# Attention's output product and the first router's logits, each in four pieces

## The diff under test

`attn_out` takes a list of tiles, and is called at four steps of a group (two in group 1) with one tile (two) each, instead of at one step with all four; its semaphore now counts tiles. The four calls of `gates(0, ...)` move into group 6, at steps 0, 1, 2 and 7. On VectorE `add_attention` and `centre2` come behind the third Z of the group (in the last group behind the second), and the sums of squares (`squares2`) of a group move into the following group, or behind the last Z. On the queue of SyncE the transposing DMA of group 3 goes ahead of the last read of the staged projections.

```diff
--- before.py
+++ after.py
@@ -44,7 +44,7 @@
 PARTS = ((0, 0, 2), (1, 0, 3), (0, 1, 4), (1, 1, 5), (2, None, 6), (3, None, 6))
 EPS = 1e-5
 BY_PE = (NG - 1,)
-GATE_STEPS = (8 * (NG - 2) + 1, 8 * (NG - 2) + 6, 8 * (NG - 1) + 5, 8 * (NG - 1) + 6)
+GATE_STEPS = tuple(8 * (NG - 2) + t for t in (0, 1, 2, 7))
 EVEN = P // 16 * 16
 STAGE = 512
 OUT_BANK, LAST_BANK = 6, (7, 3)
@@ -324,8 +324,9 @@
                 read_back(g, 0)
                 if 4 <= g < NG - 1:
                     x2_turn(g - 4)
+            x2_turn(3)
             read_back(NG - 1, 1)
-            for g in range(3, NG - 1):
+            for g in range(4, NG - 1):
                 x2_turn(g)
             for g in range(NG - 1):
                 sp.wait_ge(res_done, g + 1)
@@ -504,15 +505,15 @@
                               start=(cj == 0), stop=(cj == 1))
                 last.then_inc(z_mm, 1)
 
-            def attn_out(g):
+            def attn_out(g, tiles):
                 pe.wait_ge(z_cp, 4 * g + 4)
-                for t in range(4):
+                for t in tiles:
                     for half in range(2):
                         for c in range(4):
                             q0, q1 = R * c, min(R * c + R, P)
                             last = mm(ps[q0:q1, 7, t * F:(t + 1) * F], ZS[:, g % 2, half, t * P + q0:t * P + q1],
                                       outW[:, half, :], start=(half == 0), stop=(half == 1))
-                last.then_inc(ao_mm, 1)
+                last.then_inc(ao_mm, len(tiles))
 
             def x2_transpose(g):
                 pe.wait_ge(x2s_done, g + 1)
@@ -553,6 +554,10 @@
                     last = nc.tensor.transpose(wt[:, b, 0:P], w16[:, 8 * r + b, :], ident16[0:P, 0:P])
                 last.then_inc(wt_mm, 1)
 
+            def out_steps(g):
+
+                return {1: (6, 7), NG - 2: (3, 4, 5, 6), NG - 1: (2, 3, 5, 6)}.get(g, (3, 5, 6, 7))
+
             x_transpose(0)
             for i in range(4):
                 y_part(i)
@@ -581,12 +586,13 @@
                 if t == (5 if g == 1 else 4) and 1 <= g < NG - 2:
                     y_project(g + 2, 1)
 
-                if t == (6 if g == 1 else 3) and g >= 1:
-                    if g + 2 < NG:
+                if g >= 1 and t in out_steps(g):
+                    first_tile = out_steps(g).index(t) * 4 // len(out_steps(g))
+                    if first_tile == 0 and g + 2 < NG:
                         pe.wait_ge(xt_cp, g + 3)
-                    else:
+                    elif first_tile == 0:
                         pe.wait_ge(h2_done, g - 1)
-                    attn_out(g - 1)
+                    attn_out(g - 1, range(first_tile, first_tile + 4 // len(out_steps(g))))
                 if n in GATE_STEPS:
                     i = GATE_STEPS.index(n)
                     gates(0, slice(4 * i, 4 * i + 4))
@@ -721,7 +727,7 @@
             for e in range(3):
                 layer1(0, e)
             pe.wait_ge(h2_done, NG - 1)
-            attn_out(NG - 1)
+            attn_out(NG - 1, range(4))
             for e in range(3, E + 1):
                 layer1(0, e)
             for g in range(NG + 1):
@@ -926,13 +932,13 @@
                 bb, half = unit_of[u]
                 dve.wait_ge(z_mm, 8 * g + 2 * u + 2)
                 if g >= 2:
-                    dve.wait_ge(ao_mm, g - 1)
+                    dve.wait_ge(ao_mm, 4 * g - 4)
                 v.tensor_copy(ZS[:, g % 2, half, bb * TB:(bb + 1) * TB],
                               ps[:, 4 + bb, half * TB:(half + 1) * TB]).then_inc(z_cp, 1)
 
             def add_attention(g):
                 rows = slice(4 * g, 4 * g + 4)
-                dve.wait_ge(ao_mm, g + 1)
+                dve.wait_ge(ao_mm, 4 * g + 4)
                 dve.wait_ge(mirrored, 2)
                 v.scalar_tensor_tensor(h2[:, rows, :], ps[0:P, 7, 0:4 * F].rearrange("p (t f) -> p t f", f=F), 0.0,
                                        tok[:, rows, :], ALU.max, ALU.add).then_inc(h2_done, 1)
@@ -1091,21 +1097,23 @@
                 z_take(g - 1, 3)
                 if g + 2 < NG:
                     x_take(g + 2)
-                if g == 2:
-                    squares2(0)
                 if g + 2 < NG:
                     y_take(g + 2, 0)
+                squares2(g - 2)
                 z_take(g, 0)
                 if g + 2 < NG:
                     y_take(g + 2, 1)
-                add_attention(g - 1)
-                centre2(g - 1)
                 z_take(g, 1)
                 if g == NG - 1:
                     gate_logits(0)
+                    add_attention(g - 1)
+                    centre2(g - 1)
                 z_take(g, 2)
-                squares2(g - 1)
+                if g < NG - 1:
+                    add_attention(g - 1)
+                    centre2(g - 1)
             z_take(NG - 1, 3)
+            squares2(NG - 2)
             gate_softmax(0)
             gate_scale(0)
```

## The computation

```python
def attn(q_input, Wq, Wk, Wv, Wo):              # 8 heads of 64
    qkt = jnp.einsum('bifh,bjfh->bijh', q, k)
    attn = jax.nn.sigmoid(qkt * SCALE)
    wv = jnp.einsum('bijh,bjfh->bifh', attn, v)
    out = jax.nn.relu(wv.reshape(b * s, f * h) @ Wo)
...
h = tokens(x)
h = h + attn(layernorm(h), Wq, Wk, Wv, Wo)
h = h + ffn(layernorm(h), ...)                  # gates = softmax(x @ gW + gb), top 2 of 4
```

## The kernel as it stood

| | before |
|---|---|
| time, median of 3 runs | 160.98 us (159.87 to 161.61) |
| the profiled execution: time | 159.91 us |
| the profiled execution: span | 158.1 us |
| mean granted clock of TensorE, of full speed | 0.978 |
| busy: TensorE, ScalarE, VectorE, GpSimd | 93%, 74%, 71%, 35% |
| share of the chain that ended last: TensorE, ScalarE, VectorE | 78%, 7%, 7% |

### Profiler output for the unedited kernel

The page is one execution under the profiler, slowest core; times in us unless marked ns, Lnnn a source line. Parts: engine busy times, 40 slices in busy tenths (PEclk is TensorE's granted clock), DMA queues, the critical chain, the costliest instruction groups (busy, mean ns, idle before and its releaser), DMA issues.

```text
span 158.1 us, 6710 instructions
## 1 busy us (share of the span) xinstructions
PE 147.6 (93%) x2856; PEld 86.6 (55%) x2856; DVE 111.9 (71%) x281; ACT 117.5 (74%) x163; POOL 55.5 (35%) x102
## 2 busy tenths in 40 slices
PE   7998786999998999999999999999999999999971
PEld 2477422454565667564745545453566477476571
DVE  2597998998777667658683435789568987878661
ACT  3698883977977897969789797679738867848520
POOL 7000019696798774562617162436100000000000
PEclk9999758999999999999999999999999999999999
DMA  4480000265796684946585705010000010000112
GB/s 121 103 255 0 4 0 0 67 196 117 225 261 186 198 230 133 295 75 214 148 262 160 173 4 37 0 37 0 6 4 21 15 36 24 15 26 12 37 32 69
DMA packets 16722, 15.02 MB, mean 95 GB/s; under 512 B 4780, under 2 KB 15952, under 8 KB 16628
## 3 DMA queue, kind: packets, MB, share of 16 engines
q1 hardware_dynamic: 15924, 13.99, 33.1%
q10 hardware_dynamic: 768, 0.59, 1.2%
HBM read 9.06 MB, written 4.60 MB: 86 GB/s over the span
## 4 chain that ended last, share of the span: by engine, by line
PE 78%; ACT 7%; DVE 7%; POOL 4%; issue 2%; POOLq 0%; DVEq 0%
PE ps L502 17%; PE ps L484 16%; PE ps L610 9%; PE ps L626 9%; PE ps L513 5%; PE ps L668 4%; PE ps L636 3%; PE ps L690 2%; PE ps L711 2%; PE ps L354 2%; ACT area L1236 2%; PE ps L443 2%; PE ps L539 1%; PE ps L475 1%; ACT square L1234 1%
## 5 line engine op out<-in xcount | busy, mean ns | idle before, releaser
L1301 ACT ACTIVATE probs<-ps 125x1000 f32<-125x1000 f32 x64 | 61.4, 1008 | 11.0 <-PE ps L484 7.8
L502 PE MATMUL ps<-probs,xn 124*32 124x250 f32 (+1 forms) x512 | 39.9, 375 | 0.4 <-ACT probs L1301 0.3
L484 PE MATMUL ps<-YS,XT 128*32 128x500 f16 x448 | 35.6, 376 | 0.5 <-issue 0.4
L1319 ACT ACTIVATE area<-ps,wf 128x500 f32<-128x500 f32 x32 | 21.1, 672 | 7.6 <-PE ps L610 7.6
L502 PEld LDWEIGHTS ps<-probs,xn 124*32 124x32 f32 (+1 forms) x512 | 16.5, 109 | 12.4 <-issue 2.0
L930 DVE COPY ZS<-ps 128x250 f32<-128x250 f32 x32 | 13.0, 414 | 11.7 <-PE ps L502 11.6
L1333 ACT ACTIVATE area<-ps,wf 128x500 f32<-128x500 f32 x20 | 13.5, 677 | 4.7 <-PE ps L636 2.4
L484 PEld LDWEIGHTS ps<-YS,XT 128*32 128x32 f16 x448 | 10.9, 96 | 10.5 <-ACT probs L1301 3.9
L626 PE MATMUL ps<-area,wf 128*64 128x500 f32 x64 | 16.3, 584 | 0.0
L911 DVE CAST YP<-ps 128x500 f16<-128x500 f32 x14 | 9.5, 677 | 8.2 <-PE ps L443 8.2
L610 PE MATMUL ps<-X2T,w1h 128*64 128x500 f16 x64 | 12.5, 381 | 0.0
(11 more groups left out here) (170 smaller groups left out, 258.8 us busy)
## 6 DMA issues: line engine op xcount, KB each, us to landing
YS<-y_stage SPq DMA_DIRECT2D x28, 250.0 KB, 3.8
y_stage<-YP SPq DMA_DIRECT2D x10, 250.0 KB, 3.0
tower_out<-res SPq DMA_DIRECT2D x7, 124.0 KB
wf<-wf_in SPq DMA_DIRECT2D x1, 648.0 KB, 5.8
y_stage<-YP SPq DMA_DIRECT2D x5, 125.0 KB, 4.2
wa<-wa_in SPq DMA_DIRECT2D x1, 512.0 KB, 5.0
y_stage<-YP ACTq DMA_DIRECT2D x3, 125.0 KB, 3.9
ch<-ch_in SPq DMA_DIRECT2D x1, 160.0 KB, 4.9
```

The source lines that it names most:

```text
L484: last = mm(ps[k0:k1, 2 * (n % 2) + j, 0:TG].rearrange("p (h n) -> p h n", h=2), XT[:, g % 3, (2 * bb + cj) * P + k0:(2 * bb + cj) * P + k ...
L502: last = mm(ps[R * hh:R * hh + R, 4 + bb, half * TB:(half + 1) * TB], xn[0:keys, 4 * g + 2 * bb + cj, :], probs[0:keys, n % 3, hh, :], sta ...
L1301: fn(probs[:, n % 3].rearrange("p (j h) n -> p j (h n)", j=2), ps[0:P, 2 * (n % 2):2 * (n % 2) + 2, 0:TG], ACT.Sigmoid, scale=SCORE_SCALE) ...
L1319: fn(H1[:, g % 2, e, :], ps[:, n % 3, 0:TG], ACT.Relu, bias=wf[:, WF["b1"][0] + e:WF["b1"][0] + e + 1]).then_inc(l1_act, 1)
```

## Timing with the edit

Faster: a run takes 1.2% less time than it did.

| | before | after |
|---|---|---|
| median of 6 runs | 161.15 us (159.87 to 161.61, and one of 241.57) | 158.95 us (157.27 to 160.55) |
| ratio, 95% interval | | 0.9881 [0.9833, 0.9929] |
| profiled execution: time / span | 159.91 / 158.1 us | 159.61 / 157.8 us |
| busy: TensorE, ScalarE, VectorE | 93%, 74%, 71% | 93%, 75%, 70% |
| chain: TensorE, ScalarE, VectorE | 78%, 7%, 7% | 75%, 7%, 7% |

The kernel is 1.2% faster, 1.9 us of 161.

What follows compares the result with a forecast made beforehand. The prediction took TensorE to bound the attention groups, partly waiting for ScalarE. Gains of 1.5 us (groups 2 to 5) and 0.4 us (group 6) made 1.9 us, giving 159.1 us, range 157.7 to 161.2.

Steps and rivals of the forecast that it cites:

- The mechanism: Attention stage: TensorE has 8.35 us of work in a group of 8.72; the four pieces remove its 0.37 us of waiting.
- The step that failed: Attention groups: all 0.37 us of TensorE's waiting per group is for ScalarE, which runs dry behind the 0.89 us product step.
- The 0.4 us that the prediction added for group 6: Group 6, whose eight steps each get a piece or a quarter of the logits, gives an estimated 0.4 us more.
- The risk it named: Logits of rows 12 to 15 in group 6: late transposed input holds TensorE three or four us, time about 163.
- the sum: Attention stage: 1.5 us from groups 2 to 5 and 0.4 from group 6, together 1.9 us; other groups nothing.

## Afterwards

### Why the prediction was right, and where it was not

It said 159.1 us (157.7 to 161.2), a gain of 1.9 us; measured were 158.95 us and a ratio of 0.9881. The mechanism holds in its main part: in the attention stage TensorE bounds a group of eight steps, its work is 8.35 us and a group took 8.72, so about 0.37 us of each was TensorE standing, and the change takes that away. The period after is 8.34 us in a group that no other stand disturbs. That TensorE is the limit was shown by leaving out half of the output product: the period fell by 0.44 us before (8.72 to 8.28) and by 0.45 after (8.34 to 7.89), the half's own time.

The step that failed is whom TensorE waits for. The prediction put all 0.37 us on ScalarE, which runs dry behind the long product step. The runs showed two waits. About 0.21 us is a wait for VectorE: the `mix` (scores times values) that writes into the PSUM bank of the group's second result Z stood until VectorE had copied that Z out, and that copy stood behind the addition of the attention output and its centring. With nothing but this copy moved ahead of them, the product still in one piece, the period was 8.49 us and the kernel took 0.9931 of before [0.9896, 0.9966]; with all of VectorE's new order, 8.49 us and 0.9919 [0.9879, 0.9959]. The other 0.15 us, 8.49 to 8.34, is the wait for ScalarE, and that the four pieces take away. So the main cause of the measured 1.2% is that the wait for this copy is gone: 0.23 of the 0.38 us that a group became shorter, and by the timed runs 0.7% with that one move and 0.8% with VectorE's whole order. The end of the wait for ScalarE brings the rest; as intervals overlap, this division rests on the periods more than on the times.

The order is not the only way to end the wait for VectorE. With the product in two pieces at steps 3 and 5 and VectorE's old order the period was 8.46 us in one group and 8.70 in the next, which holds another stand, and the mix no longer stood for the copy: with half of the product ahead of it the projection at step 4 comes sooner, and so does VectorE's work, the copy by 0.43 us. In time that kernel is not clear of the one before (0.9906 [0.9852, 0.9961], but medians of 160.65 against 160.93 us). Neither change alone came to 8.34, and the new order with two pieces gave 8.49 and 8.59 us. By the program, pieces at the last two steps in the old order would hold that copy up further, so the order is also what lets the product be spread; no run tried it.

The 0.4 us that the prediction added for group 6, where each step gets a piece or a quarter of the logits, were not there. From the first scores of group 6 to the last of group 7 it was 82.42 to 98.84 before, 16.42 us, and 81.41 to 98.13 after, 16.72, of which 0.37 are one stand of TensorE in a step with logits (1.66 us for 1.29); in a second profile of the kernel after, without that stand, it was 16.33. Group 6 had no wait to take away: before, it lasted 8.60 us (82.42 to 91.02), and its work is 8.57, eight plain steps (6.80), the product (0.89) and two quarters of the logits (0.88). A quarter of the logits costs 0.44 us on top of a plain step, wherever it is put. With the logits moved, and one transposing DMA for their sake, the kernel took 0.9984 of before [0.9947, 1.0022]; with everything but that move the period was 8.36 us and the median 158.85 us against 160.76.

The risk it named, a late transposed input for the logits that come earlier, didn't come true: the last quarter's step holds a stand of 0.2 to 0.4 us, but behind the third of its four matmuls, when the wait for the input, which stands ahead of the first, was over. It is one of the stands for instructions of the last section.

So by the periods 1.5 us of the sum is accounted for (0.37 in each of groups 2 to 5) and the 0.4 of group 6 is not; what makes up the difference to the measured 1.9 us is open. It lies within the interval of the measured gain (1.1 to 2.7 us) and is smaller than the scatter of single runs, as TensorE stands now and then by 0.2 to 1.3 us in mid-work. That the forecast sum, with a term in it that was not there, met the measured gain to 0.1 us is luck.

### What to carry to other kernels

When one engine bounds a loop, add up its work and compare it with the period; the difference is the most that any reordering can bring, here 0.37 of 8.72 us. Then look for who holds it by the distances between the starts of its instructions and not by the list of waits, since a short wait hides under the modelled end of a pipelined matmul. A copy that frees a bank for the bounding engine goes ahead of work whose result nobody waits for yet: here that one move, alone, took 0.23 us off a group of the 0.38 that the whole change did.

### What was not expected of the hardware

Four matmuls of 8 columns with 125 columns of weights, set between matmuls in column tiles of 32, cost 0.44 us a step; sixteen of the same columns in tiles of 32 cost 0.10. The Trainium skill, "TensorEngine Tiling (Array Packing)", Key Properties, says that changing the tiling mode, and not just the tile, drains TensorE. The trace fits that with at most some 0.2 of the 0.34 us between the two forms: the first of the four starts 0.10 us later than a next scores would (83.67, where the mix at 83.15 takes 0.42), and the scores at 84.00 start 0.13 us behind the last. In between the four go one after the other, 0.20 us from the first start to the last, where the sixteen in tiles of 32 are through in 0.10 altogether. No run separates the change of form from that.

TensorE stood 0.98, 1.06 and 1.26 us between the second and the third matmul of one scores step in three profiles, and not at all there in others; the DMA engines were some 60% busy in that slice of the profile after. The lists of waits name no releaser. The Trainium skill, "Runtime: NRT & Kernel Launch", Instruction fetch mechanics, says that an engine fetches its instructions in blocks of 16 KiB over a DMA queue and that this is mostly hidden; the profile has 23 packets, 0.38 MB in all, on an instruction queue.

The traces show that these are waits for instructions. In the kernels without half of the product TensorE has 512 instructions fewer (256 matmuls and 256 weight loads) and that queue has 21 packets, so a packet of 16 KiB holds 256 instructions. The fourteen profiles list 17 stands of TensorE in the attention stage with no releaser, 0.15 to 1.26 us each. Counted over its matmuls, weight loads and semaphore instructions, any two of them in one program lie a multiple of 256 apart, and each ends 1.25 to 1.59 us after a packet landed: 50.90 after 49.48 in the kernel after, 50.26 after 48.80 in its second profile, 51.36 after 50.05 with only the copy moved. Taken in order, the first such place with the first packet, the second with the second, TensorE nowhere in the fourteen profiles went on sooner than 1.23 us after the packet had landed; at most places it had landed long before, and nothing shows. So TensorE stood where its next block of instructions came late. No run changed the fetching, and why a packet comes late in one execution and not in the next is open.
